# One block of programs for all stages, head 0's weights loaded in the second linear layer, and half of the page copies issued by SyncE in attention

## What was changed

All programs stand in one block, so an engine goes from one stage to the next without waiting for the others; where a stage's tile lies over an older tile, a wait on a semaphore stands in the program. Tiles that several stages use are allocated together, and tiles of attention are put in another order. x comes in eight tiles after the router weights. Adapter pairs 2 and 3 of layer 1 take turns in two raw tiles and are loaded after pairs 0 and 1 are used. In layer 2, ScalarE and VectorE split head 0's weights between the steps of the layer, and the stores of x's first half are issued as soon as it is ready. GpSimd copies only four of the eight key heads of every page; SyncE copies the other four in attention, four pages in each of 32 slots.

```diff
+        block = ctx.enter_context(nc.Block())
         with ExitStack() as early:
-            t = tiles_of_layers(nc, early)
-            layer0(nc, a, const, xT, banks, row_scratch, t)
-            layers12(nc, a, const, xT, banks, x_scratch, kv_scratch, t)
-        attention(nc, a, out, const, xT, banks, x_scratch, row_scratch, kv_scratch)
+            t = tiles_of_layers(nc, early, sem, index)
+            layer0(nc, a, const, xT, banks, row_scratch, t, block, sem)
+            layers12(nc, a, const, xT, banks, kv_scratch, t, block, sem)
+        attention(nc, a, out, const, xT, banks, x_scratch, row_scratch, kv_scratch, t, block, sem)
...
+def copy_page(eng, t, a, kv_scratch, at, group):
+
+    b, n = divmod(at, NPP)
+    heads = slice(group * HK // 2, (group + 1) * HK // 2)
+    page = eng.value_load(t.index[0:1, 2 * NB + at:2 * NB + at + 1], min_val=0, max_val=PAGES - 1)
+    eng.dma_start(kv_scratch[b:b + 1, :, heads, n, :].rearrange("o k h (i f) -> (o k) h i f", i=2),
+                  a["L3_cond_kv_pages"][bass.ds(page, 1), :, heads].rearrange("o k h (i f) -> (o k) h i f", i=2)).then_inc(t.pages_copied[group], 16)
...
 # layer 0, SyncE
-            sp.dma_start(xT[:, :, 0:HALF], a["x"][0]).then_inc(x_in[0], 16)
             sp.dma_start(aw_raw[:, :, :], a["L0_cond_A_Wr"]).then_inc(aw_in, 16)
+            for n in range(NB):
+                sp.dma_start(xT[:, :, n * T:(n + 1) * T], a["x"][n]).then_inc(x_in[n], 16)
...
-            for m in range(4):
+            for m in range(2):
                 load_pair(sp, t, a, m, pair_raw(m))
             for s in range(C, C + RAW):
                 sp.wait_ge(w0_lo, s - RAW + 1)
                 load_block(sp, t, a, s)
             sp.dma_start(t.bias2[:, :], a["L2_cond_b"]).then_inc(t.bias_in, 16)
+            for m in range(2, 4):
+                sp.wait_ge(t.b_ready, m - 1)
+                load_pair(sp, t, a, m, pair_raw(m))
             for b in range(NB):
                 sp.wait_ge(row_made, b + 1)
                 sp.dma_start(row_scratch[b], rows[:, b % 2, :]).then_inc(row_stored[b % 2], 16)
-            sp.wait_ge(row_stored[0], 16 * NB // 2)
-            sp.wait_ge(row_stored[1], 16 * NB // 2)
...
 # layers 1 and 2, ScalarE's silu
+                if step == 0:
+                    act.wait_ge(t.row_stored[0], 16 * NB // 2)
+                    act.wait_ge(t.row_stored[1], 16 * NB // 2)
...
 # layers 1 and 2, GpSimd
+            pool.wait_ge(t.index_in, 48)
             for at in range(NB * NPP):
...
+                copy_page(pool, t, a, kv_scratch, at, 0)
             pool.wait_ge(rank_filled, 4)
             pool.memset(a2[:, :, :, 2, :].bitcast(fp32), 0.0).then_inc(a2_zero, 1)
-            pool.wait_ge(pages_copied, 16 * NB * NPP)
...
 # attention, SyncE
+            def store_x(half):
+                sp.wait_ge(t.xs_lo, (5 + half) * C)
+                for b in range(4 * half, 4 * half + 4):
+                    sp.dma_start(x_scratch[b].rearrange("p (k c t) -> p k c t", k=2, c=C),
+                                 t.xs[half][:, :, :, b % 4 * T:(b % 4 + 1) * T].bitcast(fp32)).then_inc(t.x_stored, 16)
+
+            sp.wait_ge(t.lin_filled, 4 * C)
+            for i in range(RING + 2):
+                load_w(i)
+            load_row(0)
+            sp.wait_ge(t.pages_copied[0], 16 * NB * NPP)
+            load_k(0)
+            load_v(0)
+            load_w(RING + 2)
+            load_w(RING + 3)
+            store_x(0)
+            sp.wait_ge(t.x_stored, 16 * 4)
             load_x(0)
-            for i in range(RING):
+            load_x(1)
+            for i in range(RING + 4, BLOCKS):
                 load_w(i)
...
+            store_x(1)
+            sp.wait_ge(t.x_stored, 16 * NB)
             for i in new_blocks(0):
                 load_w(i)
             for u in range(-1, UNITS):
                 load_row(u + 2)
                 load_x(u + 3)
+                for at in range(4 * (u + 1), 4 * (u + 2)):
+                    if at < NB * NPP:
+                        copy_page(sp, t, a, kv_scratch, at, 1)
+                if u + 2 == UNITS // 2:
+                    sp.wait_ge(t.pages_copied[1], 16 * NB * NPP)
                 load_k(u + 2)
                 load_v(u + 2)
...
 # attention, ScalarE (VectorE has the matching low halves in the same order)
+            for i in range(3):
+                weights_hi(i)
+            t.rank_d_hi_of(3)
+            for i in range(3, 5):
+                weights_hi(i)
+            t.x_hi(0, 4 * C)
+            rank_rows_hi(nc, act, t, 4)
+            for i in range(5, 7):
+                weights_hi(i)
+            t.rank_d_hi_of(4)
+            for i in range(7, BLOCKS):
+                weights_hi(i)
+            t.x_hi(1, 5 * C)
             for u in SLOTS:
                 for h in range(REP):
                     exps(u, h)
+                if u == -1:
+                    act.wait_ge(t.x_stored, 16 * NB)
+                    for n in range(NB):
+                        act.wait_ge(acc_turned, n + 1)
+                        nc.scalar.copy(acc[:, n, :], bank(1 + n % 7)).then_inc(acc_copied, 1)
...
 # attention, GpSimd's rotation of the first queries
+                if u == 0:
+                    pool.wait_ge(t.x_stored, 16 * NB)
```

More of the change, by code:

```diff
@@ L77, in sb, with sem @@
             return ctx.enter_context(nc.sbuf_tensor(name, shape, dt))
+        def sem(name):
+            return ctx.enter_context(nc.semaphore(name))
         const = sb("const", [P, K_END])
         xT = sb("xT", [P, C, NT])
+        index = sb("index", [1, 2 * NB + NB * NPP], i32)
         x_scratch = nc.dram_tensor("x_scratch", (NB, P, 2 * C * T), fp32, kind="Internal").ap()
@@ L109, in tiles_of_layers @@
     t.bo = sb("bo", [P, 2, D], fp32r)
+    t.a = sb("a_stack", [P, 2, 2, C, 4, 3 * R], fp32r)
+    t.a2_raw = sb("a2_raw", [P, NB, C, R])
+    t.rank_d = sb("rank_d", [P, 2, HALF], fp32r)
+    t.rank_dm = sb("rank_dm", [P, HALF])
+    t.bias2 = sb("bias2", [P, C])
     t.a_raw = sb("a_raw", [P, 4, A_ROW])
-    t.a = sb("a_stack", [P, 2, 2, C, 4, 3 * R], fp32r)
     t.ad = sb("ad_stack", [P, FC, 3, 4, R], fp32r)
@@ L114, in tiles_of_layers @@
     t.b = sb("b_stack", [3 * 2 * R, 2, 2, FPAD], fp32r)
-    t.a2_raw = sb("a2_raw", [P, NB, C, R])
-    t.index = sb("index", [1, 2 * NB + NB * NPP], i32)
-    t.bias2 = sb("bias2", [P, C])
+    t.rank = sb("rank", [6 * R, 2, 2, 2 * T], fp32r)
     t.w_in = [sem(f"lw_in{n}") for n in range(RAW)]
@@ L125, in tiles_of_layers @@
     t.b_in, t.b_hi, t.b_ready = sem("b_in"), sem("b_hi"), sem("b_ready")
-    t.a2_in, t.bias_in, t.rows_stored = sem("a2_in"), sem("bias_in"), sem("rows_stored")
+    t.a2_in, t.bias_in = sem("a2_in"), sem("bias_in")
     t.lin_filled, t.x_new, t.xs_hi, t.xs_lo = sem("lin_filled"), sem("x_new"), sem("xs_hi"), sem("xs_lo")
+    t.row_stored = [sem("row_stored0"), sem("row_stored1")]
+    t.pages_copied, t.x_stored = [sem("pages_copied0"), sem("pages_copied1")], sem("x_stored")
     return t
@@ L223, in pair_hi @@
 def pair_hi(nc, act, t, m, raw):
-    act.wait_ge(t.b_in, 128 if m < 4 else 32 * (m + 1))
+    act.wait_ge(t.b_in, 64 * (m // 2 + 1) if m < 4 else 32 * (m + 1))
     nc.scalar.copy(t.b[:, m // 2 % 2, m % 2, :], raw).then_inc(t.b_hi, 1)
@@ L233, in pair_ready, with layer0 @@
     nc.vector.scalar_tensor_tensor(own, own.bitcast(fp32), const[0:6 * R, K_BS:K_BS + 1], raw, ALU.mult, ALU.add).then_inc(t.b_ready, 1)
-def layer0(nc, a, const, xT, banks, row_scratch, t):
+def copy_page(eng, t, a, kv_scratch, at, group):
[4 more added lines that the diff above has]
+                  a["L3_cond_kv_pages"][bass.ds(page, 1), :, heads].rearrange("o k h (i f) -> (o k) h i f", i=2)).then_inc(t.pages_copied[group], 16)
+def layer0(nc, a, const, xT, banks, row_scratch, t, block, sem):
     ident = const[:, K_ID:K_BM]
@@ L267, in layer0 @@
         rows = sb("rows", [P, 2, ROW])
-        b_more = sb("b_more", [3 * 2 * R, 3, FPAD])
+        b_more = sb("b_more", [3 * 2 * R, FPAD])
         def pair_raw(m):
-            return t.b_raw[:, :] if m == 0 else b_more[:, m - 1, :]
-        const_in, small_in, aw_in, x_in = sem("const_in"), sem("small_in"), sem("aw_in"), [sem("lx_in0"), sem("lx_in1")]
+            return t.b_raw[:, :] if m % 2 == 0 else b_more[:, :]
+        const_in, small_in, aw_in, x_in = sem("const_in"), sem("small_in"), sem("aw_in"), [sem(f"lx_in{n}") for n in range(NB)]
         aw_hi, aw_lo = sem("aw_hi"), sem("aw_lo")
@@ L280, in layer0 @@
         reduced, waves, lens_ready = sem("reduced"), sem("waves"), sem("lens_ready")
-        turned_w, row_made, row_stored = sem("turned_w"), sem("row_made"), [sem("row_stored0"), sem("row_stored1")]
+        turned_w, row_made, row_stored = sem("turned_w"), sem("row_made"), t.row_stored
         step, padded = sem("step"), sem("padded")
-        block = ctx.enter_context(nc.Block())
         def tile(half_or_all, n):
@@ L290, in _ @@
         def _(sp):
-            sp.dma_start(xT[:, :, 0:HALF], a["x"][0]).then_inc(x_in[0], 16)
```

(77 more changed lines are left out.)

8 lines of the change are left out of this document (2 added, 6 removed).

## The program it belongs to

```python
x = x + L0(x)   # 512x512 linear, router over 8 experts, top-2 gates, rank-16 adapters
x = x + L1(x)   # gate/up to 1376, silu, down; a rank-16 adapter chosen for each sequence
x = x + L2(x)   # 512x512 linear with bias, a rank-16 adapter chosen for each sequence
x = x + L3(x)   # attention: 32 query heads, 8 key heads, 16 cached pages of 32 keys and 128 new keys
# in L3, for each sequence b:
kc = k_cache[block_table].reshape(bsz, 512, HK, D)   # the pages are gathered by index
vc = v_cache[block_table].reshape(bsz, 512, HK, D)
k_all = concatenate([kc, k]); v_all = concatenate([vc, v])
o = softmax(where(valid, q @ k_all.T * SCALE, -1e30)) @ v_all
out = o.reshape(bsz, 128, 4096) @ Wo.T
```

## The kernel as it stood

| what | value |
|---|---|
| median of three runs | 1483.59 us |
| profiled execution: its own time, and its span | 1485.98 us, 1484.3 us |
| TensorE (PE) busy | 1398.9 us, 94% |
| VectorE (DVE), ScalarE (ACT), GpSimd (POOL) busy | 903.6, 917.2 and 856.1 us |
| page copies (kv_scratch, GpSimd's DMA queue) | 128 issues of 256 KB, 33.56 MB |
| PE busy in tenths, 40 slices of 37.1 us | 6789869996799999999999999999999999999996 |
| PEclk in tenths, the same slices | 9989979998799999999999999999999999999998 |

### One profiled run, no edit

One profiled execution on the slowest core, in us unless ns is written; L12 is line 12 of the kernel. 1 busy time (PEld: TensorE's weight loads), 2 busy tenths in 40 slices (PEclk: granted clock), 3 DMA queues, 4 the chain that ended last, 5 costly groups with the idle time before them and its releaser, 6 DMA issues.

```text
span 1484.3 us, 24142 instructions
## 1 busy us (share of the span) xinstructions
PE 1398.9 (94%) x7836; PEld 1206.4 (81%) x7836; DVE 903.6 (61%) x1903; ACT 917.2 (62%) x2333; POOL 856.1 (58%) x1073
## 2 busy tenths in 40 slices
PE   6789869996799999999999999999999999999996
PEld 6578658785588888888888888888888888888884
DVE  5654344433466676666766676666766677666763
ACT  3343223321677777777777777777777777777772
POOL 3944440000476767777677667767777776776560
PEclk9989979998799999999999999999999999999998
DMA  7289992314634434343344334343343434343321
GB/s 217 112 273 338 322 327 93 107 38 118 197 119 121 121 104 134 108 134 104 113 132 123 113 104 142 110 123 111 112 132 111 132 104 120 117 131 90 89 76 57
DMA packets 203219, 201.39 MB, mean 136 GB/s; under 512 B 142549, under 2 KB 152022, under 8 KB 201046
## 3 DMA queue, kind: packets, MB, share of 16 engines
q1 hardware_dynamic: 198278, 165.79, 37.7%
q0 software_dynamic: 4096, 33.56, 6.3%
q10 hardware_dynamic: 720, 0.51, 0.1%
HBM read 188.81 MB, written 44.56 MB: 157 GB/s over the span
## 4 chain that ended last, share of the span: by engine, by line
PE 71%; DVE 1%; DMA 1%; ACT 1%; POOL 0%; issue 0%; SPq 0%; POOLq 0%; DVEq 0%
PE banks L1060 20%; PE banks L1061 20%; PE banks L1062 20%; PE banks L1122 9%; PE banks L1144 2%; DMA w_raw<-in_L_cond_weights 1%; PE banks L1145 0%; DVE probs L1392 0%; DVE pT L1414 0%; DVE probs L1407 0%; ACT pT L1221 0%; ACT w L1240 0%; DVE w L1384 0%; POOL roped L1328 0%; DVE oT L1437 0%
## 5 line engine op out<-in xcount | busy, mean ns | idle before, releaser
L1414 DVE TENSOR_TENSOR pT<-banks,pT 128x512 fp32r<-128x512 f32 x320 | 221.1, 692 | 230.0 <-ACT pT L1221 230.0
L1221 ACT CAST pT<-banks 128x512 fp32r<-128x512 f32 x320 | 187.7, 587 | 187.0 <-PE banks L1122 178.6
L1392 DVE CUSTOM_DVE_ANT_0 probs<-banks,row,factor 128x640 f32<-128x640 f32 x256 | 221.2, 883 | 96.9 <-PE banks L1062 93.5
L1185 ACT ACTIVATE probs<-probs,stat 128x640 f32<-128x640 f32 x256 | 212.0, 829 | 89.3 <-DVE stat L1392 89.3
L1060 PE MATMUL banks<-w,xb 128*128 128x512 f32 (+1 forms) x512 | 196.4, 384 | 3.7 <-DVE w L1384 2.4
L1122 PEld LDWEIGHTS banks<-const,probs 128*128 128x128 f32 x1280 | 154.5, 141 | 53.1 <-DVE probs L1407 18.3
L1122 PE MATMUL banks<-const,probs 128*128 128x128 f32 x1280 | 193.6, 274 | 3.1 <-DVE probs L1407 3.1
L1062 PE MATMUL banks<-w,xb 128*128 128x512 f32 (+1 forms) x512 | 174.4, 341 | 0.0
L1061 PE MATMUL banks<-w,xb 128*128 128x512 f32 (+1 forms) x512 | 174.3, 340 | 0.0
L1060 PE MATMUL banks<-kT,qT 128*128 128x320 f32 x512 | 158.9, 310 | 4.5 <-DVE qT L1431 4.3
L1062 PE MATMUL banks<-kT,qT 128*128 128x320 f32 x512 | 158.8, 310 | 0.0
(11 more groups left out here) (189 smaller groups left out, 3573.9 us busy)
## 6 DMA issues: line engine op xcount, KB each, us to landing
row<-row_scratch SPq DMA_DIRECT2D x64, 576.0 KB, 3.8
kv_scratch<-in_L_cond_kv_pages POOLq DMA_DIRECT2D x128, 256.0 KB, 4.5
xb<-x_scratch SPq DMA_DIRECT2D x64, 512.0 KB, 4.7
w_raw<-in_L_cond_weights SPq DMA_DIRECT2D x80, 256.0 KB, 3.0
lw_raw<-in_linear_weights SPq DMA_DIRECT2D x74, 256.0 KB, 5.3
k_raw<-kv_scratch SPq DMA_DIRECT2D x64, 256.0 KB, 3.3
v_raw<-kv_scratch SPq DMA_DIRECT2D x64, 256.0 KB, 2.7
row_scratch<-rows SPq DMA_DIRECT2D x8, 576.0 KB, 2.8
```

Source lines behind the costliest of these rows:

```text
L1185: nc.scalar.activation(probs[:, h, :], probs[:, h, :], ACT.Exp, bias=stat[:, h:h + 1], scale=-1.0, accum_out=sums[:, 0, h:h + 1]).then_inc ...
L1221: nc.scalar.copy(pT[g % 2][:, 0, :], PT[g % 2]).then_inc(pt_hi, 1)
L1392: nc.vector.tensor_tensor_reduce(out=probs[:, h, :].rearrange("p (n k) -> p n k", n=2), in0=score_pair(h), in1=row[u % 2][:, 4 * DH:ROW].r ...
L1414: nc.vector.tensor_tensor(pT[g % 2][:, 1, :], PT[g % 2], pT[g % 2][:, 0, :].bitcast(fp32), ALU.subtract).then_inc(pt_lo, 1)
```

## Measured

Slower: a run takes 0.93% more time than it did.

The kernel takes 1496.71 us (median; 1496.15 to 1501.30) against 1484.18 us before, measured beside it: 12.5 us more, ratio 1.0093 with a 95% interval of 1.0074 to 1.0112. It is slower, by 0.9% and clear of the noise. The profiled execution took 1496.15 us, with a span of 1494.4 us.

The account below looks back on a forecast made before the run. TensorE, busy for 94% of the span, was taken to set the end, so only holes before attention could be won: 3, 8, 17 and 15 us, together 43 us, for 1441 us, range 1427 to 1458.

Parts of the forecast that it names:

- The start, 3 us: Kernel start: with router weights loaded ahead of x, and x in tiles, ScalarE casts them earlier; estimated 3 us.
- The end of layer 0, 8 us: End of the first block: TensorE goes on at 67.7 us, not 78.5; 10.8 us less 3, so 8 us.
- the 3 us taken off for later pairs and queued weight loads: End of the first block: 3 of 10.8 us deducted for later adapter pairs and weight loads queued behind row stores.
- The down stage, 17 us for half the copies: First half's down stage: halving page copies lets weights and adapter pairs land before they are wanted; 17 us.
- The entry into attention, 15 us: Before attention: head 0's weights loaded and split earlier bring first scores from 397.56 to near 382 us; 15 us.
- Half the copies in attention, hidden in the loads' slack: Attention: the half of the page copies moved there should hide in the loads' slack of one unit.
- the way to the other side: Attention: SyncE's copies delay key, value and weight loads of 32 units by 2 us each; near 1505 us; slower 0.04.

## Looking back

### Why the prediction was wrong

The prediction was 1441 us, a gain of 43 us in four parts; the kernel took 1496.71 us, 12.5 more than before. The main cause is three new delays that the change brings with it: adapter pairs loaded ahead of the row tables' stores, head 0's weights loaded and split ahead of layer 2's last steps, and page copies, with an outermost dimension of 2, among attention's loads. Taken out one at a time, they gave back 10.6, 15.1 and 6.1 us; with all three out, the kernel took 1462.81 us, 33.9 us less. That is still a gain of 22 and not of 43 us over the kernel before, as the 17 us forecast for the down stage came in none of these kernels.

**The start, 3 us: right.** The router weights, loaded first, are cast at 5.0 and not at 10.1 us, and the first matmul comes 2.8 us earlier.

**The end of layer 0, 8 us: right in itself, and lost to a new wait.** The next stage begins at 66.1 and not at 78.5 us. The step that failed is the 3 us taken off for later pairs and queued weight loads. Adapter pairs 2 and 3 now stand ahead of the row stores in SyncE's program; GpSimd, with two row tiles, waited 10.5 us for a free one, its tables ended at 83.8 and not at 75.2 us, and the weight loads and the first silu waited for them. With two row stores put ahead of the pairs the loads came 10.5 us earlier, the kernel took 1486.10 us, and the first half's last silu came at 141.7 us, 10.7 earlier than before the change, near the 11 us forecast for these two parts. The price should have been read from the order of one engine's program, not from the time at which each tile is ready.

**The down stage, 17 us for half the copies: nothing came of it.** The step that failed is that halving the copies would let adapter pairs and weights land before they are wanted. A DMA share of 92% in the stretch of the holes was taken for their cause. From the first half's last silu to the last split of its ranks it took 56.1 us before and 58.2 us after; in the four kernels measured here that have the halved copies and all pairs it took 58.2 to 60.9 us, in the five with whole copies 52.7 to 56.1. What the whole copies cost lies ahead of this stage: put back, they made that silu 6.6 us later. With the four later adapter pairs neither loaded nor split, and the halved copies left as they were, the stage took 36.7 us, TensorE had no hole there and the half ended 21 us earlier. In the kernels before and after, each of these pairs goes through one raw tile: load, ScalarE, VectorE, then the next load, some 11 us a pair (SyncE issued them at 159.7, 171.6 and 182.5 us), and ScalarE, waiting for a pair in its order (26.6 us in three waits), does not split the down weights behind it. The waits of ScalarE before named the pairs (24.3 us in three), and the prediction did not rest on them. That the bytes have no part in it is not shown: within the chain a pair's load took 6.0 to 7.3 us to land, and pairs loaded ahead of the copies took 3.4 to 3.7. Nor was the test of half the bytes a clean one, as the halved copies also had another shape.

**The entry into attention, 15 us: the size was right, and the step that failed is that the earlier weights would cost nothing on the way.** Head 0's weights were put into the queues of SyncE, ScalarE and VectorE ahead of steps of layer 2. VectorE and ScalarE stood waiting for the weights, and layer 2's last residual, behind them in VectorE's order, was added at 372.8 and not at 355.5 us; the first scores came 4.0 us later than before. With the first weights loaded earlier and the last three split behind layer 2, the first scores came 15.1 us earlier, at 386.5, and the kernel took 1481.64 us. With all three delays out, the way from the second half's ranks to the first scores took 60.8 us, against 74.9 before the change: 14 us, near the 15.

**Half the copies in attention, hidden in the loads' slack: wrong, and the one loss that was named as the way to the other side.** There it had been put at 2 us in each of 32 units, for a time near 1505 us; it was 8.7 us in all, in units 0 to 33. That the measured time came near 1505 us all the same is chance: the other delays and the missing 17 us make up the rest. Neither SyncE's issue time nor the bytes cost it. Four heads of a page can't be merged with the two kinds into one dimension, so the copy's outermost dimension became 2 where it had been 16. Extra copies of the same size, issued by SyncE in the same place, cost 8.9 us with 2 outermost (1499.53 us) and nothing with 8 (1490.64 us, against 1490.61 with none). With 2 outermost the keys landed 8.9 us after their issue, with 8 after 3.8. In 3 us in which the loads waited behind the copies with 2 outermost, the DMA engines' mean busy share was 0.13, the time of about 2 of the 16, an estimate from that share. The page "DMA: Bandwidth & Descriptors" of the Trainium skill, in its section on why a DMA increments its semaphore by 16, states that a DMA is spread over the largest number of engines up to 16 that divides its outermost dimension on both sides; by that the changed copy would go over 2 engines and the reordered one over 8. The two runs agree in that the order alone decides, and the share of 0.13 agrees with 2 engines; that the reordered copy ran on 8, no view here shows.

What stays open: how the cost in the down stage divides between the pairs' chain, their own bytes and splits, and the copies' traffic, as no run has halved copies of the old shape; and why a value load's issue is held, not only its data late, when such copies are under way.

### What to carry to other kernels

When work is moved into an earlier stage, write down for each engine what it would now wait for ahead of the old steps: a load in front of a step in the same queue delays that step even if the data of both are independent, and two such places took 10.6 and 15.1 us here. When a copy is cut in parts, look at the outermost dimension that remains, since the same bytes cost 8.9 us or nothing by it. And a high DMA share beside an idle engine need not be its cause: ask which tile the idle engine's releaser waited for, and when halving a transfer, keep its shape, or two things change at once.

### What the runs showed of the hardware that had not been expected

A DMA that stands behind slow ones on SyncE's queue can be more than late: its issue can hold the engine. The value load's issue took 0.32 us in the kernel before and 5.5 to 8.6 us behind four copies with 2 outermost (units 1 to 31), while the key load, issued just ahead of it, took 0.38 us. The slow copies left the DMA engines mostly idle: their mean busy share was 0.13 in 3 us in which the loads behind the copies waited. And GpSimd's copies were issued no faster for being half as large: one every 1.11 us with 256 KB (from 80 us on), one every 1.24 us with 128 KB (from 88 us on).
